# A depthwise convolution on 8 Trainium2 cores: tap rows interleaved and issued by GpSimd, corners moved in one run, narrower side matrices

### Which function is being tuned?

```python
def _dw_conv_bn(x, w, gamma, beta):
    C = x.shape[1]; p = w.shape[-1] // 2
    y = jax.lax.conv_general_dilated(x, w, window_strides=(1, 1), padding=((p, p), (p, p)),
        dimension_numbers=('NCHW', 'OIHW', 'NCHW'), feature_group_count=C)
    mean = jnp.mean(y, axis=(0, 2, 3), keepdims=True)
    var = jnp.var(y, axis=(0, 2, 3), keepdims=True)
    inv = jax.lax.rsqrt(var + EPS)
    return (y - mean) * inv * gamma.reshape(1, -1, 1, 1) + beta.reshape(1, -1, 1, 1)
...
x = x + _dw_conv_bn(_ln_c(x), w_large, ...) + _dw_conv_bn(_ln_c(x), w_small, ...)   # (16, 96, 56, 56)
t = t + _L0_ffn_ref(_ln_t(t), ...)
x = x + _L1_conv_ref(_ln_c(x), ...)      # window attention
t = t + _L1_ffn_ref(_ln_t(t), ...)       # experts
```

### What was edited?

Six edits:

- **One line for a channel.** The high and the low values of a column now lie side by side (TALL = 40 values each, STEP = 80), in one tensor `line`, stored by one transfer in place of two. VectorE clears one tensor in place of two.
- **38 columns in place of 48, both halves at once.** The 128 rows of a channel go out as two transfers of 64 rows. Each row reads 38 columns x 80 values = 3040 f16 (6080 bytes), into the place where these columns belong; the other columns of `taps` are cleared once, by GpSimd, in the statistics stage.
- **GpSimd issues them.** The first three channels too: they are loaded in the statistics stage as soon as the lines are stored, and no longer by SP at its end. In the convolution `load_next_taps` stands in GpSimd's order ahead of `join` and is gone from ScalarE's.
- **Corners in one run a row.** Each of the four corner transfers moved 4 rows in 4 pieces of 496 values; now 4 rows of 2416 values in one piece (the gaps between the pieces are moved too).
- **Narrow side matrices.** The side loads of `small_taps` move 64 values a row in place of 512. The rest is zero, set once by GpSimd, and SP waits for that (`small_set`).
- The spreads read the same number of values with a stride of 80 in place of 40.

```diff
-STEP = TR + KL + 1
+TALL = TR + KL + 1
+STEP = 2 * TALL
+TAP_COLS = 8
-LINE = RUN + (TC - 1) * STEP + TR
+LINE = (4 * TC) * STEP
...
 def load_taps(eng, lines, channel_buffers, c):
-    for half in range(2):
-        eng.dma_start(taps[c % RING][:, half, :], bass.AP(lines.tensor, lines.offset + (half * C + c) * LINE,
-                                                          [[STEP, TC], [1, TR], [1, RUN]])).then_inc(t_loaded[c % RING], 16)
+    for k in range(TC // TAP_COLS):
+        first = TC - (k + 1) * TAP_COLS + 1
+        filled = slice(first * STEP, (first + KL + TAP_COLS - 1) * STEP)
+        at = lines.offset + c * LINE + (k * TAP_COLS + first) * STEP
+        eng.dma_start(taps[c % RING][k * TAP_COLS * TR:(k + 1) * TAP_COLS * TR, filled],
+                      bass.AP(lines.tensor, at, [[STEP, TAP_COLS], [1, TR], [1, filled.stop - filled.start]])).then_inc(t_loaded[c % RING], 16)
...
-            (ring[2 * SIDE:2 * SIDE + EDGE * TR], rows(EDGE, 0, [[TR * PARTS_OF_PAIR, EDGE], [SMALL_ROW, TR]])),
+            (ring[2 * SIDE:2 * SIDE + EDGE * TR, right], rows(EDGE, TC - EDGE, [[per, EDGE], [SMALL_ROW, TR]], EDGE)),
...
-            sp.wait_ge(lines_stored, 48)
-            load_taps(sp, lines, channel_buffers, 0)
+            sp.wait_ge(lines_stored, 32)
+            sp.wait_ge(small_set, SMALL_RING)
             load_small_taps(sp, small_lines, channel_buffers, 0)
             for n in range(1, PLACES):
                 load_pair(sp, x_tile, channel_buffers, n)
-            for c in range(1, RING):
-                load_taps(sp, lines, channel_buffers, c)
...
             pool.memset(tile_x[:], 0.0).then_inc(tiles_set, 1)
+            for t in taps_of_ring:
+                pool.memset(t[:], 0.0).then_inc(taps_cleared, 1)
+            pool.wait_ge(taps_cleared, RING)
+            pool.wait_ge(lines_stored, 32)
+            for c in range(RING):
+                load_taps(pool, lines, channel_buffers, c)
+            for t in channel_buffers[2]:
+                pool.memset(t[:, 1], 0.0).then_inc(small_set, 1)
...
-                    shifted(eng, n, (to, 1), ring_x, first, EDGE * EDGE, 1, BLOCK_ROW + BLOCK_ROW * right)
+                    shifted(eng, n, (to, 1), ring_x, first, EDGE * EDGE, 1, BLOCK_ROW + BLOCK_ROW * right,
+                            ((1, (3 * GROUP + GROUP_BLOCKS) * B),))
...
-            staggered(C, [(end_of_pair(join), FINISH)])
+            staggered(C, [(load_next_taps, SPREAD), (end_of_pair(join), FINISH)])
...
-                          (copy_large, CONVOLVE), (copy_small, CONVOLVE), (load_next_taps, SPREAD), (load_x1, X1_LOADED),
+                          (copy_large, CONVOLVE), (copy_small, CONVOLVE), (load_x1, X1_LOADED),
```

More of the change, by code:

```diff
@@ L140, in load_small_taps @@
     at = small_lines.offset + n * SMALL_LINE
-    rows = lambda row, col, sizes: bass.AP(small_lines.tensor, at + row * SMALL_ROW + col * TR * PARTS_OF_PAIR, sizes + [[1, PIX * PARTS_OF_PAIR]])
+    per = TR * PARTS_OF_PAIR
+    rows = lambda row, col, sizes, cols=TC: bass.AP(small_lines.tensor, at + row * SMALL_ROW + col * per, sizes + [[1, cols * per]])
+    left, right = slice(0, EDGE * per), slice((TC - EDGE) * per, TC * per)
     centre, ring = small_taps[n % SMALL_RING][:, 0], small_taps[n % SMALL_RING][:, 1]
@@ L146, in load_small_taps @@
             (ring[SIDE:2 * SIDE], rows(EDGE + TR, 0, [[TR * PARTS_OF_PAIR, EDGE_COLS], [SMALL_ROW, EDGE]])),
-            (ring[2 * SIDE:2 * SIDE + EDGE * TR], rows(EDGE, 0, [[TR * PARTS_OF_PAIR, EDGE], [SMALL_ROW, TR]])),
-            (ring[2 * SIDE + EDGE * TR:RING_PIX], rows(EDGE, EDGE + TC, [[TR * PARTS_OF_PAIR, EDGE], [SMALL_ROW, TR]]))):
+            (ring[2 * SIDE:2 * SIDE + EDGE * TR, right], rows(EDGE, TC - EDGE, [[per, EDGE], [SMALL_ROW, TR]], EDGE)),
+            (ring[2 * SIDE + EDGE * TR:RING_PIX, left], rows(EDGE, EDGE + TC, [[per, EDGE], [SMALL_ROW, TR]], EDGE))):
         sp.dma_start(to, source).then_inc(small_loaded[n % SMALL_RING], 16)
@@ L429, in every_shift @@
         def every_shift(c, half):
-            whole = taps[c % RING][:, half, :]
+            whole = taps[c % RING][:, half * TALL:]
             return bass.AP(whole.tensor, whole.offset, [list(whole.ap[0]), [TR, 5], [STEP, 3 * TC], [1, TR]])
@@ L436, in spread_to, with shifted @@
             return matrices[:, c % 2, half].rearrange("p a b (c r) -> p a (b c) r", r=TR)
-        def shifted(eng, n, to, source, first, count, step, from_block):
+        def shifted(eng, n, to, source, first, count, step, from_block, pieces=((GROUP * B, 4), (1, GROUP_BLOCKS * B))):
             per_to = RING * RING_RUN
@@ L502, in _, with load_next_taps @@
             pool.wait_ge(sums_cleared, 2)
+            def load_next_taps(c):
+                if c + RING < C:
+                    pool.wait_ge(hi_spread, c + 1)
+                    pool.wait_ge(lo_spread, c + 1)
+                    load_taps(pool, lines, channel_buffers, c + RING)
             def add_small_part(n):
@@ L2309, in program @@
         channel_buffers = (right("x_c", [PIX, PLACES, 2, COLS], F32),
-                           [right(f"taps{u}", [PIX, 2, RUN], F16) for u in range(RING)],
+                           [right(f"taps{u}", [PIX, RUN], F16) for u in range(RING)],
                            [right(f"small_taps{u}", [PIX, 2, PIX * PARTS_OF_PAIR], F16) for u in range(SMALL_RING)],
```

32 lines of the change are left out of this document (12 added, 20 removed).

### Where does the old version spend its time?

One profiled execution on the slowest core, in us unless ns is written; L12 is line 12 of the kernel. 1 busy time (PEld: TensorE's weight loads), 2 busy tenths in 40 slices (PEclk: granted clock), 3 DMA queues, 4 the chain that ended last, 5 costly groups with the idle time before them and its releaser, 6 DMA issues. The chain is left out here.

```text
span 1673.8 us, 33608 instructions; the slowest of 8 cores (1645.8 to 1673.8 us)
## 1 busy us (share of the span) xinstructions
PE 1463.6 (87%) x12114; PEld 980.6 (59%) x12114; DVE 1250.8 (75%) x2647; ACT 1046.7 (63%) x1643; POOL 465.2 (28%) x614
## 2 busy tenths in 40 slices
PE   5758999889999989898996979968899986799998
PEld 2325666557776667575774535535666664466665
DVE  6874676558886657575756978978999995588888
ACT  3544555445555545554654649956888885688886
POOL 5000222212221212222227821002555554111110
PEclk9988999989999999999998979987999997699999
DMA  9998999989999989899940000000000000011111
GB/s 251 237 228 191 217 220 222 192 196 225 232 223 203 210 188 226 194 214 208 222 110 1 1 1 1 1 1 2 3 3 2 3 3 1 19 53 55 55 56 59
DMA packets 95813, 197.79 MB, mean 118 GB/s; under 512 B 17396, under 2 KB 58040, under 8 KB 95474
## 3 DMA queue, kind: packets, MB, share of 16 engines
q10 hardware_dynamic: 38118, 124.86, 32.6%
q1 hardware_dynamic: 57532, 70.79, 18.4%
HBM read 169.38 MB, written 4.89 MB: 104 GB/s over the span
## 5 line engine op out<-in xcount | busy, mean ns | idle before, releaser
L535 PE MATMUL p_large<-tile_x,p_matrices 128*128 128x240 f16 (+5 forms) x1440 | 430.1, 299 | 13.5 <-DVE p_matrices L694 13.5
L536 PE MATMUL p_large<-tile_x,p_matrices 128*128 128x240 f16 (+5 forms) x1440 | 429.5, 298 | 0.0
L537 PE MATMUL p_large<-tile_x,p_matrices 128*128 128x240 f16 (+5 forms) x1440 | 429.1, 298 | 0.0
L508 POOL TENSOR_TENSOR x<-x,p_small_part 128x336 f32<-128x336 f32 x47 | 43.2, 920 | 571.3 <-ACT p_small_part L657 571.3
L608 ACT ACTIVATE p_matrices<-taps 128x1920 f16<-128x1920 f16 x96 | 172.4, 1796 | 42.2 <-issue 42.2
L535 PEld LDWEIGHTS p_large<-tile_x,p_matrices 128*128 128x128 f16 x1440 | 146.6, 102 | 68.5 <-ACT p_matrices L608 14.2
L702 DVE BATCH_NORM_STATS2 p_part<-p_y 128x6 f32<-128x448 f32 x96 | 60.2, 627 | 160.8 <-ACT p_y L631 82.1
L536 PEld LDWEIGHTS p_large<-tile_x,p_matrices 128*128 128x128 f16 x1440 | 142.2, 99 | 54.9 <-issue 4.1
L537 PEld LDWEIGHTS p_large<-tile_x,p_matrices 128*128 128x128 f16 x1440 | 142.1, 99 | 51.5 <-issue 4.2
L1800 POOL TENSOR_TENSOR a_p_lo<-a_p_f,a_p_hi 128x384 f16<-128x384 f32 x128 | 114.4, 914 | 120.5 <-ACT a_p_f L1651 119.7
L630 ACT ACTIVATE p_y<-p_large 128x336 f32<-128x336 f32 x96 | 42.5, 443 | 132.8 <-PE p_large L537 132.8
(11 more groups left out here) (356 smaller groups left out, 4020.1 us busy)
## 6 DMA issues: line engine op xcount, KB each, us to landing
taps<-lines ACTq DMA_DIRECT2D x186, 480.0 KB, 8.5
x_c<-in_x_tile ACTq DMA_DIRECT2D x46, 448.0 KB, 11.4
p_ring_x<-tile_x SPq DMA_DIRECT2D x288, 62.0 KB
m_gates<-gates SPq DMA_DIRECT2D x16, 588.0 KB, 4.9
p_x_in<-in_x_tile SPq DMA_DIRECT2D x20, 448.0 KB, 7.9
x<-in_x_own ACTq DMA_DIRECT2D x24, 336.0 KB, 11.1
p_x_in<-in_x_tile SPq DMA_DIRECT2D x20, 336.0 KB, 10.6
small_taps<-small_lines SPq DMA_DIRECT2D x48, 128.0 KB
```

The source lines that it names most:

```text
L535: pe.matmul(out, t_hi, hi, start=first, stop=False)
L536: pe.matmul(out, t_hi, lo, start=False, stop=False)
L537: return pe.matmul(out, t_lo, hi, start=False, stop=last)
```

### What were the times without the change?

| | |
|---|---|
| median of 3 runs | 1678.87 us (1674.96 to 1711.59) |
| profiled execution, its own time | 1675.6 us |
| span of core 6 in it | 1673.8 us (cores 1645.8 to 1673.8) |
| busy, share of the span | PE 87%, VectorE 75%, ScalarE 63%, GpSimd 28% |
| transfers | 197.79 MB, mean 118 GB/s |
| largest groups | 45 large matmuls a channel, x1440 for each of three lines, about 430 us each |

### What did the forecast say?

SP's lap, lengthened by nearly full DMA engines, was taken to hold PE over 14.25 us a pair. Of 77.7 us excess, 12 and 9 stay: 56.7 saved, 9 lost ahead, so 1675.6 - 47.7 = 1628 us, range 1608 to 1690.

### Did it help?

Faster: a run takes 2.7% less time than it did.

The changed kernel takes 1632.76 us, the median of 4 runs (1629.83 to 1638.38); the kernel before took 1680.47 us beside it on the same chip. The ratio is 0.9731, with a 95% interval from 0.9686 to 0.9776: faster by 2.7%. The profiled execution took 1629.83 us, 45.8 less than that of before (1675.6). Some executions of each kernel are slower because one die shows a lower granted clock (1711.59 us is one of them): the medians in this document include them, the ratios and their intervals leave them out.

A forecast was written before the change was run, and what follows sets the result against it.

The forecast's parts named there:

- What bounds the convolution: Convolution: SP's queue makes one lap a pair (corners, edges, their landing), 14.65 us or more, over PE's 14.25.
- Demand 89% of the engines: Convolution transfers: fewer bytes cut the DMA time a pair from 14.6 to 12.7 us, 89% of 14.25 instead of 102%.
- Landing of the edges 5.5 us, lap 12.5: SP's queue: landing midway between 7.25 us loaded and 3.7 drained; with 2.8 + 4.2 us of issue, a 12.5 us lap.
- Rival 1: SP's edges land no sooner, or by half the expected gain: 1680 or 1642 us, middle 1661; chance 22%.
- Corners and sides worth next to nothing: SP's loads, priced in bytes a pair: side matrices -0.15 us, corners +0.07 us, with 64 pieces becoming 16.
- 12 us of stops left within the convolution: PE's stops: 12 us of the excess kept for those that remain, between 0 and 30.
- the excess: Convolution: 754.6 us against 676.9 at PE's pace, 77.7 over: 54.9 of waits, 22.8 of clock.
- 16.5 us a lap from 185.40 to 367.05 us: SP's queue in the old convolution: 11 laps of 16.5 us each, taken as issue, landing and little else.
- 9 us ahead of the convolution: Statistics: 2.33 MB of taps ahead of x cost 10.3 us at 226 GB/s, taken as 9 for short gaps.
- GpSimd's issue 1 us, hidden: GpSimd in the convolution: four tap issues a pair, 1 us each, hidden, with room for 2.5 us a transfer.
- Rival 2: GpSimd's issues become the bound from 2.5 us a transfer; at 3.5 us +110 us, 1795 us; chance 11%.
- Rival 3: Tap transfers of 64 rows use always the same half of the engines: +185 us, 1860 us; chance 5%.

The follow-up runs named there:

- e1: The changed kernel, but each of the two transfers a channel carries all 48 columns (7680 bytes a row): 1723.15 us, ratio 1.0301 to the kernel before.
- e5: The changed kernel, but ScalarE issues the taps at its old place and SP the first three channels: 1754.7 us, ratio 1.0411 to the kernel before.
- e10: The kernel before, with the corner transfers left out from the fourth pair on (partly wrong results): 1629.89 us, ratio 0.9726.
- e2: The kernel before, its taps unchanged (128 rows, 48 columns) but issued by GpSimd: 1685.94 us, ratio 1.0068.
- e7: The changed kernel with one transfer of 128 rows and 46 columns a channel: 1684.82 us, ratio 1.0043 to the kernel before.
- e11: The changed kernel with four transfers of 32 rows and 34 columns a channel: 1631.64 us, ratio 0.973 to the kernel before.
- e4: The changed kernel, the first three channels' taps held back until the statistics' last two chunks are under way: 1629.0 us, ratio 0.9738 to the kernel before.
- e3: The kernel before, with only the corners in one run a row and the narrow side matrices: 1655.11 us, ratio 0.9891.

### Why was the prediction right, and where it missed?

The forecast was 1628 us, with the range from 1608 to 1690, and faster as the likeliest. Measured: 1632.76. Its own sum, 47.7 us off the profiled execution, stands against 45.8.

- **What bounds the convolution** (SP's lap over PE's 14.25 us): right. Without the corners the kernel before runs close to PE's pace with all its bytes.
- **Demand 89% of the engines:** wrong. The share stayed at 0.99 to 1.00, since the taps' and SP's queues moved fewer bytes a second (200 GB/s for 226, 178 for 197). The failed step is "ScalarE's queue moves 226 GB/s", carried over to a transfer of another form on another queue; e1 shows the form's price.
- **Landing of the edges 5.5 us, lap 12.5:** too good. The 3.7 us "when drained" was misread. SP issues the `small_taps` between the edges and the corners, and this alone fills the time (before, between the rows at 359.28 and 367.05 of the earlier trace rows):

```profile
363.37 3.64 SPq L149 DMA_DIRECT2D small_taps<-small_lines  x5
```

  So 3.7 us is the least that can be read there, and no landing time; the middle of 5.5 rests on it. In the mean of the stretch the landing fell from 8.03 to 7.24 us and the lap from 15.64 to 14.36, just to PE's pace. The text said that the forecast fails if the edges still take 7 us to land; they do, and it did not fail, because 1.3 us a lap was all that PE lacked. By the sum's own condition, a landing within 7.25 us, 7.24 only just meets it: the forecast left 1.75 us of room and had none, so that it held is in part luck. Rival 1 was nearer in the landing, but priced the time it would take at 1642 us or more by a mean lap of 15 us.
- **Corners and sides worth next to nothing:** wrong, counted in bytes only. They are worth 11 us on top of the rest and some 20 alone. Of the 1.3 us that a lap lost, the issue gave 0.4 (corners 2.83 to 2.57, edges 4.42 to 4.26 us, means of the same stretch), the landing 0.8.
- **12 us of stops left within the convolution:** 5.6. **The first stop 3 us:** 9.9. The two misses nearly cancel, by luck. All that stays of the excess is 20.0 us (698.03, less 1.1 for the spread and 676.9 for 95 channels); the sum left 21.0.
- **16.5 us a lap from 185.40 to 367.05 us, with "little else" in it:** five of these 11 laps carry the loads for a later stage, so they overstate what the landing costs. The 15.64 us from 200 to 800 us is the fairer figure, and close to the 15.9 that rival 1 uses.
- **Reckoned on one core.** The excess of 77.7 us is that of the slowest core, whose convolution was 11 us longer than the mean of the eight. That the cores would draw together, 10 us of the gain, is in no term of the sum.
- **9 us ahead of the convolution:** 12.2. The taps ahead of x cost 10.2 (last square at 115.75 us, 105.52 with e5, which differs only in who issues the taps, and in SP loading the first behind x); that is the 10.3 worked out from the bytes, without the gaps that I took off. The other 2.0 us I had called free (below).
- **GpSimd's issue 1 us, hidden:** 0.57 us, hidden. The lock that the spreads might hold against it could not show: GpSimd issues only when both spreads of the channel are done, and none of its 186 issues in the convolution overlaps one of VectorE's. Rival 2 falls.
- **Rival 3** (the same eight engines) does not hold for GpSimd, but holds for ScalarE, at a median of 1755 us; why not at my 1860 is not shown.

### What carries over to other kernels?

Look for a queue that stands still inside a loop until its own transfers have landed, and compare its lap with the pace of the engine it feeds: here 1.3 us a lap were worth 57 us on the slowest core, and the number of transfers and their issue count in it beside the bytes. What else the queue issues in the loop, such as loads for a later stage, lengthens the lap too. Read the time between two issues as a landing only where the queue issues nothing in between. A transfer whose shape is changed has a new rate, and a busy share of 1.00 was reached here at rates 10% apart, so a saving in bytes must not be priced at the old rate. Where a load is moved ahead of a stage that is bound by transfers, it cost its whole time here (10.2 us), and where it was moved behind it, it met the first transfers of the next stage.

### What did the runs show of the hardware?

**A full share says little of the rate.** The DMA engines show 1.00 at 223 GB/s (e10) and 1.00 at 202 (after, 372 to 510 us). The rate goes with the number of rows in a transfer of taps, and little with their length. Rate over share from 200 to 800 us, all issued by GpSimd: 224 GB/s with 128 rows of 3840 bytes (e2, 211 at 0.94), 218 with 128 rows of 7360 (e7, 207 at 0.95), 207 with 64 rows of 7680 (e1, 201 at 0.97), 203 with 64 rows of 6080 (after), 201 with 32 rows of 5440 (e11, 191 at 0.95). What costs the rate in the transfers of fewer rows is not shown.

**VectorE waits for GpSimd's clears.** A conversion of 98x288 values takes 0.30 us in the kernel before. In the changed kernel, and with e4's four clears more behind the first three, it takes until they end. VectorE's rows (before, after, e4), and GpSimd's clears (after, then e4's two):

```profile
31.23 0.30 DVE L1291 CAST a_w_hi<-a_w 98x288 f16<-98x288 f32 x1
```

```profile
31.02 2.16 DVE L1302 CAST a_w_hi<-a_w 98x288 f16<-98x288 f32 x1
```

```profile
31.10 3.92 DVE L1303 CAST a_w_hi<-a_w 98x288 f16<-98x288 f32 x1
```

```profile
23.25 9.76 POOL L272 MEMSET taps<- 128x3840 f16 x3
```

```profile
23.24 9.76 POOL L272 MEMSET taps<- 128x3840 f16 x3
32.95 1.90 POOL L274 MEMSET small_taps<- 128x512 f16 x4
```

The clears end at 33.01 us in the changed kernel and at 34.85 in e4; the conversion ends at 33.18 and 35.02, 0.17 later in both, and 0.16 to 0.17 later in all ten kernels that have these clears. The Trainium skill (SBUF — State Buffer, "Who interferes with whom") has the two engines share a pair of ports, as a lock that one instruction holds to its end, for casts of this kind; here the row shows it, at 1.9 us. I had looked for this lock between GpSimd's issues and the spreads, where the order of the program keeps them apart, and called the clears free. That it makes up the 2.0 us that e5 keeps is not shown: the first edges of the eight cores lie within 4 us of each other in one execution (115.0 to 119.0 before), and e3, whose conversion takes 0.31 us, also has them 1.1 us later than before on its slowest core.
